# A top-k threshold search of five proportional moves in place of seven halvings, and the next batch's transposes moved into the last shared down step

## The diff under test

The search makes five moves, each proportional to how far the count is from the middle of the eight ranks. ScalarE's squares of the shared weights become a Gram matrix on TensorE, whose diagonal VectorE sums. Batch 0's x is loaded ahead of the shared weights. GpSimd no longer blends x; two fused operations on VectorE do it. Hidden rows come before the moves of the same step, the moves stand in the first three steps, and the transposes of the masked entries and of z come earlier. Experts 0 to 7 in place of 0 to 5 are split before the last period.

```diff
-HALVINGS = 7
+GAINS = (1.19, 0.80, 0.635, 0.40, 0.22)
+MOVES = len(GAINS)
...
-QUANTILE = 0.524
-GUESS = SHIFT + SPREAD * (QUANTILE - 0.1)
-GUESS_RANGE = SPREAD * 0.75
+QUANTILE = 0.5175
+GUESS = SHIFT + SPREAD * QUANTILE
+DENSITY = N * 0.348 / SPREAD
...
+MIDDLE = TOPK_KEEP - (RANKS + 1) / 2
...
-        AT_STEP = [1, 2, 2, 2]
+        AT_STEP = [1, 2, 2]
...
-        POOL_JOIN, POOL_Z = {2: 0, 3: 4}, {2: 1, 3: 5}
+        POOL_JOIN, POOL_Z = {2: 1, 3: 6}, {2: 2, 3: 7}
...
-        HIGH_AT = {(1, 4): 0, (1, 5): 1, (2, 4): 4, (2, 5): 5}
-        LAST_FIRST = 6
+        HIGH_AT = {(1, 2): 0, (1, 4): 1, (1, 5): 2, (2, 0): 4, (2, 2): 5, (2, 4): 6, (2, 5): 7}
+        LOW_AT = {(1, 3): 0, (2, 0): 4, (2, 3): 5}
+        LAST_FIRST = 8
...
             def load_batch(b):
-                if b == 0:
-                    sp.dma_start(c_in, ctxt[b].rearrange("(t p) d -> p t d", p=P)).then_inc(sm(f"ctx_in{b % 2}"), 16)
+                if b == 1:
                     for a, w in enumerate((sw1, sw3)):
...
-                for t in range(NT):
-                    gp.tensor_scalar(x1[b % 2][:, t, :], x1[b % 2][:, t, :], sc1[:, 0, t:t + 1], sc1[:, 2, t:t + 1],
-                                     ALU.mult, ALU.add).then_inc(sm("blended"), 1)
...
-            def square_shared():
-                act.wait_ge(sm("sw13_in"), 64)
-                for a in range(2):
...
+            def keep_first():
+
+                dve.wait_ge(sm("standard_set"), 1)
+                for t in KEEP_DVE:
+                    dve.wait_ge(sm("sim_made"), t + 1)
+                    dve.tensor_scalar(S[:, t, :], bank(t), sc3[:, RS, t:t + 1], sc3[:, BIAS, t:t + 1], ALU.mult, ALU.add).then_inc(sm("sim_done"), 1)
+
+            def square_shared():
+
+                dve.wait_ge(sm("gram_made"), 1)
+                dve.wait_ge(sm("squared"), 1)
+                link(dve.tensor_tensor(A[:, 1, 0:P], bank(GRAM)[:, 0:P], ident[:], ALU.mult))
+                link(dve.tensor_reduce(wsq[:, 0:1], A[:, 1, 0:P], AX.X, ALU.add))
...
+            def move(b, i):
...
+                gain = GAINS[i] / DENSITY
...
                 for t in dt:
                     follow(dve.tensor_scalar(junk[:, t, :], S[:, t, :], tD[:, t:t + 1], None, ALU.is_ge, ALU.add,
                                              accum_out=cnt[:, t:t + 1]))
+                    if t == 0:
+
+                        dve.wait_ge(sm("tA_set"), MOVES * b + i + 1)
+                        follow(dve.scalar_tensor_tensor(tB[:], middle[:], -gain, tD[:], ALU.mult, ALU.add))
                 settle()
...
-                link(dve.tensor_scalar(okc[:, d], cnt[:, d], float(TOPK_KEEP), -0.5, ALU.is_ge, ALU.add))
-                link(dve.scalar_tensor_tensor(tD[:, d], okc[:, d], GUESS_RANGE / 2 * 2.0 ** -i, tD[:, d], ALU.mult, ALU.add))
+                link(dve.scalar_tensor_tensor(tD[:, d], cnt[:, d], gain, tB[:, d], ALU.mult, ALU.add))
...
             sim_stats(0)
-            stats1(0)
-            start_halving(0)
-            sum_squares(0)
-            for i in range(HALVINGS):
-                halve(0, i)
+            stats1(0, range(NT - 1))
+            keep_first()
+            start_moves(0)
+            for i in range(MOVES):
+                move(0, i)
                 if i == 0:
+                    stats1(0, range(NT - 1, NT))
+                if i == MOVES - 3:
+                    square_shared()
+                    sum_squares(0)
+                if i == MOVES - 2:
                     keep_total(0)
-                if i == HALVINGS // 2:
+                if i == MOVES - 1:
                     scale(0)
...
+                        if b < B - 1 and s == STEPS - 1:
+                            low_z(b + 1)
                         if b < B - 1 or s < STEPS - 1:
                             add_y(b, s - SC)
...
+            pe.wait_ge(sm("sw13_in"), 64)
+            blocks = 2 * KC * FS // P
+            for i in range(blocks):
+                block_of = w13_sb[:, i * P:(i + 1) * P]
+                ins = pe.matmul(bank(GRAM)[:, 0:P], block_of, block_of, start=(i == 0), stop=(i == blocks - 1))
+            ins.then_inc(sm("gram_made"), 1)
+            turn_ctx(1)
             pe.wait_ge(sm("consts_made"), 1)
             total_squares(0, bank(7)[:, 0:1])
-            turn_ctx(1)
             make_g(1)
...
-                        elif s == 8 and b + 1 < B:
-                            shared_down(b, s - SC, range(3))
+                        elif s == 7 and b + 1 < B:
+                            shared_down(b, s - SC, range(4))
                             turn_a(b + 1)
-                            shared_down(b, s - SC, range(3, SC))
+                            shared_down(b, s - SC, range(4, SC))
...
+                        elif s == STEPS - 1:
+                            shared_down(b, s - SC, range(Z_CUT))
+                            turn_z(b + 1)
+                            shared_down(b, s - SC, range(Z_CUT, SC))
...
                 if b + 1 < B:
-                    turn_z(b + 1)
                     if b + 2 < B:
                         similar(b + 2)
```

More of the change, by code:

```diff
@@ L160, in build @@
         halves = sb("halves", [P, BITS + 1])
+        middle = sb("middle", [P, NT])
+        tB = sb("tB", [P, NT])
         mv3 = sb("mv3", [P, NT, 2])
@@ L243, in build @@
         W2_JUNK = 3
-        LAST_CUT = 3
+        GRAM = 5
+        KEEP_DVE, KEEP_ACT = (0, 1), (2, 3)
+        LAST_CUT, Z_CUT = 3, 3
         W2_SQUARED = {5: (0, 1), 6: (2, 3, 4, 5, 6, 7)}
@@ L285, in build, with moves_at @@
         INV_USED = {6: range(0, INV_BUFS), 7: range(INV_BUFS, SLOTS * TT)}
-        def halving_range(s):
+        def moves_at(s):
             return range(sum(AT_STEP[:s]), sum(AT_STEP[:s + 1])) if s < len(AT_STEP) else []
         def counted(b, i):
-            before = sum(len(split_tiles(c)[1]) for c in range(b)) * HALVINGS
+            before = sum(len(split_tiles(c)[1]) for c in range(b)) * MOVES
             return before + (i + 1) * len(split_tiles(b)[1])
@@ L327, in load_batch @@
                     sp.dma_start(x1[b % 2][:, t, :], x[b, t * P:(t + 1) * P]).then_inc(sm(f"x_in{b % 2}"), 16)
+            sp.dma_start(c_in, ctxt[0].rearrange("(t p) d -> p t d", p=P)).then_inc(sm("ctx_in0"), 16)
             load_batch(0)
@@ L334, in _ @@
             sp.dma_start(sw2_sb[0:FS - full * P, full, :], sw2[full * P:FS]).then_inc(sm("sw2_in"), 16)
-            sp.wait_ge(sm("squared"), 3)
             def load_expert(n):
@@ L410, in _ @@
             gp.sem_inc(sm("ident_made"), 1)
+            for t in range(NT):
+                n_act = ACT_TILES[True]
+                const(gp.memset(middle[:, t:t + 1], MIDDLE if t < NT - n_act else MIDDLE - N / 2))
+            gp.sem_inc(sm("middle_made"), 1)
             for i in range(BITS + 1):
@@ L475, in blend @@
                 link(gp.tensor_scalar(sc1[:, 2, :], sc1[:, 1, :], -1.0, None, ALU.mult))
-                link(gp.tensor_scalar(sc1[:, 0, :], sc1[:, 0, :], 1.0, None, ALU.add))
-                for t in range(NT):
-                    gp.tensor_scalar(x1[b % 2][:, t, :], x1[b % 2][:, t, :], sc1[:, 0, t:t + 1], sc1[:, 2, t:t + 1],
-                                     ALU.mult, ALU.add).then_inc(sm("blended"), 1)
+                gp.tensor_scalar(sc1[:, 0, :], sc1[:, 0, :], 1.0, None, ALU.add).then_inc(sm("blend_set"), 1)
             def norm_rows(b):
@@ L490, in _ @@
                     standard(b)
+                    blend(b)
                     if b == 0:
                         norm(0)
-                    blend(b)
                 if b == 2:
@@ L577, in keep_sims @@
             def keep_sims(b):
-                for t in range(NT):
+                for t in range(NT) if b else KEEP_ACT:
                     act.wait_ge(sm("sim_made"), NT * b + t + 1)
@@ L595, in count @@
             def count(b, i):
-                act.wait_ge(sm("tA_set"), HALVINGS * b + i + 1)
+                act.wait_ge(sm("tA_set"), MOVES * b + i + 1)
                 for t in split_tiles(b)[1]:
@@ L612, in turn_z, with square_gate @@
                     act.copy(zT[b % 2][:, 0, k, :], bank(k)).then_inc(sm("zT_high"), 1)
-            def square_shared():
-                act.wait_ge(sm("sw13_in"), 64)
-                for a in range(2):
[L618 to L621, removed]
+            def square_gate():
+                act.activation(A[:, 0, 0:KC * E], gwT[:].rearrange("p k e -> p (k e)"), ACT.Square, accum_out=wsq[:, 1:2]).then_inc(sm("squared"), 1)
             def square_expert(n):
@@ L627, in square_expert @@
                 if n:
-                    act.wait_ge(sm("squared"), 3 + n)
+                    act.wait_ge(sm("squared"), 1 + n)
                 act.activation(w13_in[:, 0], w13_in[:, g + 1], ACT.Square, accum_out=wsq[:, 3 + g:4 + g]).then_inc(sm("squared"), 1)
@@ L670, in _ @@
             keep_g(0)
-            square_shared()
+            act.wait_ge(sm("w_ev"), 2)
+            square_gate()
             keep_sims(0)
-            for i in range(HALVINGS):
```

(101 more changed lines are left out.)

## The program it belongs to

```python
def xattn(h, adj_raw, Wq, Wk, gamma_raw):      # h = ctx, adj_raw = layernorm(x)
    ...
    sim = jnp.einsum('bhnd,bhmd->bnm', Q, K) / (jnp.sqrt(jnp.float32(d)) * H)
    k = max(1, int(n * TOP_K_RATIO))           # 153 of 512
    topk_vals = jax.lax.top_k(sim, k)[0]
    threshold = topk_vals[:, :, -1:]
    sparse_mask = (sim >= threshold).astype(sim.dtype)
    A_learned = jax.nn.sigmoid(sim) * sparse_mask
    A_learned = (A_learned + jnp.swapaxes(A_learned, -1, -2)) * 0.5
    gamma = jax.nn.sigmoid(gamma_raw)
    return (1.0 - gamma) * adj_raw + gamma * A_learned

x = x + xattn(ctx_512, layernorm(x), Wq, Wk, gamma_raw)
# mixture of 8 experts of width 352, 2 per token, and a shared one of width 704
x = x + ffn(layernorm(x), gate_w, w1, w3, w2, sw1, sw3, sw2)
```

## Where the time went without the edit

| what | us |
| --- | --- |
| median of 3 runs | 599.69 |
| the profiled execution, its own time | 596.67 |
| the profiled execution, its span in the trace | 594.9 |
| TensorE matmuls (PE) busy | 528.8 (89%) |
| VectorE (DVE) busy | 456.1 (77%) |
| ScalarE (ACT) busy | 322.3 (54%) |
| GpSimd (POOL) busy | 221.8 (37%) |

### Its profile

How to read it: one execution, slowest core, us unless ns; L and a number is a source line. 1 busy time by engine, 2 the same in 40 slices (tenths; PEclk the granted TensorE clock), 3 DMA queues, 4 the chain that set the end, 5 groups by cost and what they waited for, 6 DMA issues and landing times.

```text
span 594.9 us, 10422 instructions
## 1 busy us (share of the span) xinstructions
PE 528.8 (89%) x2915; PEld 300.1 (50%) x2916; DVE 456.1 (77%) x1067; ACT 322.3 (54%) x552; POOL 221.8 (37%) x332
## 2 busy tenths in 40 slices
PE   7128999989999989989896999999999999999970
PEld 4017643444444534444363566666666666666630
DVE  2698789868888889879995578787787787887860
ACT  2872256994662556353395455555555555555530
POOL 2433250505152533420003145454554554555432
PEclk9559999989999999989999999999999999999995
DMA  7992102133000500070083235445454454454432
GB/s 249 367 396 98 72 19 81 66 117 114 1 1 18 195 0 2 0 248 1 1 317 108 72 57 91 85 77 97 74 86 90 71 88 88 74 91 83 62 45 35
DMA packets 32718, 57.01 MB, mean 96 GB/s; under 512 B 3624, under 2 KB 14120, under 8 KB 32688
## 3 DMA queue, kind: packets, MB, share of 16 engines
q0 software_dynamic: 8736, 20.45, 20.0%
q1 hardware_dynamic: 22368, 35.41, 16.9%
q10 hardware_dynamic: 1584, 0.79, 0.5%
HBM read 37.77 MB, written 18.87 MB: 95 GB/s over the span
## 4 chain that ended last, share of the span: by engine, by line
PE 58%; DVE 16%; ACT 12%; issue 5%; DMA 4%; POOL 2%; SPq 1%; ACTq 0%; POOLq 0%; DVEq 0%
PE ps L1500 23%; PE ps L1518 12%; PE ps L1402 8%; PE ps L1387 5%; ACT w_sb L629 3%; ACT ps L639 3%; PE ps L1414 3%; PE ps L1392 3%; DVE junk L829 3%; PE ps L1509 2%; DMA out<-room,ridx 2%; DMA w_sb<-in_L_ffn_sw 2%; DVE w_sb L977 2%; DVE arena L983 1%; ACT room L583 1%
## 5 line engine op out<-in xcount | busy, mean ns | idle before, releaser
L1500 PE MATMUL ps<-w_sb,room 128*128 x936 | 147.5, 314 | 4.5 <-DVE room L1159 4.5
L1500 PEld LDWEIGHTS ps<-w_sb,room 128*128 128x128 f16 x936 | 91.7, 98 | 59.2 <-issue 5.6
L1154 DVE SCALAR_TENSOR_TENSOR sw_sb<-arena,scl,sw_sb 128x1536 f16<-128x1536 f16 x39 | 71.0, 1820 | 47.9 <-ACT sw_sb L747 47.9
L535 POOL DMA_INDIRECT out<-room,ridx x39 | 63.9, 1638 | 96.4 <-issue 78.0
L1402 PE MATMUL ps<-sw_sb,arena 128*128 128x512 f32 x192 | 90.3, 609 | 3.4 <-DVE arena L997 3.4
L747 ACT ACTIVATE sw_sb<-arena,scl 128x1536 f16 x39 | 61.4, 1576 | 44.9 <-PE ps L1518 42.7
L1387 PE MATMUL ps<-arena 128*128 128x512 f16 x352 | 81.2, 383 | 3.8 <-DVE arena L997 3.8
L1518 PE MATMUL ps<-sw_sb,room 128*128 128x512 f16 (+1 forms) x351 | 82.2, 379 | 1.3 <-DVE room L1148 1.3
L1402 PEld LDWEIGHTS ps<-sw_sb,arena 128*128 128x128 f32 x192 | 33.4, 189 | 52.5 <-issue 48.4
L522 POOL DMA_INDIRECT room<-z_rows,gidx x39 | 40.9, 1048 | 43.4 <-POOL gidx L516 29.0
L1387 PEld LDWEIGHTS ps<-arena 128*128 128x128 f16 x352 | 34.2, 99 | 45.2 <-DVE arena L997 4.8
(11 more groups left out here) (213 smaller groups left out, 838.4 us busy)
## 6 DMA issues: line engine op xcount, KB each, us to landing
w_sb<-in_L_ffn_w SPq DMA_DIRECT2D x16, 704.0 KB, 7.2
arena<-in_L_ffn_w SPq DMA_DIRECT2D x7, 768.0 KB, 7.9
out<-arena SPq DMA_DIRECT2D x17, 256.0 KB, 2.1
arena<-in_x SPq DMA_DIRECT2D x16, 256.0 KB, 6.8
z_rows<-room SPq DMA_DIRECT2D x4, 1024.0 KB, 5.6
w_sb<-in_L_ffn_sw SPq DMA_DIRECT2D x2, 1280.0 KB, 8.3
sw_sb<-in_L_ffn_sw SPq DMA_DIRECT2D x1, 1280.0 KB, 11.4
room<-in_ctx ACTq DMA_DIRECT2D x3, 256.0 KB, 2.9
```

The source lines that it names most:

```text
L535: gp.indirect_dma_start(out=out[:], out_offset=bass.IndirectOffsetOnAxis(ap=ridx[par][:], axis=0), in_=ysb[par], in_offset=None, compute_o ...
L1154: dve.scalar_tensor_tensor(w2hl[par][:, 1], w2_v[:, bass.ds(e, 1), :, :].rearrange("p a c n -> p (a c) n"), scl[:, 2, 0:1], w2hl[par][:, 0 ...
L1500: ins = pe.matmul(bank(EH + 2 * par + a)[:, 0:FI], zgT[par][:, hz, k, :], w13_v[:, bass.ds(e + E * a, 1), k, hw, :].rearrange("p a i -> p ...
```

## Expected

TensorE was taken as nearly always busy from about 80 us to the expert loop at 325 us, after a serial 66 us start; 3 us (start) plus 12 (waits) make 15, so 599.69 becomes about 584.5 us, range 576 to 594.

## Timing with the edit

New time over old: 0.9732, so faster.

The changed kernel takes 584.07 us (median of 4 runs, 580.86 to 585.14) against 600.36 us (median of 4 runs, 595.67 to 602.13): a ratio of 0.9732, 95% interval 0.9663 to 0.98. The profiled executions have spans of 579.1 and 594.9 us, a difference of 15.8.

What follows compares the result with a forecast made beforehand.

Steps and rivals of the forecast that it cites:

- The start: Serial chain of the first 66 us: fewer, earlier counting rounds offer 8.8 us, the Gram wait eats most; 3 us won.
- the pass: Sum of squares on TensorE in the start: 44 fp32 matmuls, two passes each, 0.189 us a pass, 16.6 us.
- TensorE's waits: In the periods, waits for hidden rows, z and first expert rows total 13.6 us; 12 counted as won.
- The moves in the periods: Two moves fewer in each period save VectorE and ScalarE work mostly hidden behind TensorE; no separate gain in the sum.
- The transposes inside the last shared down step: In the periods, they cover the copy of z; part of the 12 us of waits won.
- The experts' split: Two fewer experts are left for the last period; part of the 12 us of waits won.
- The recount: One row's count missing the eight-rank window sends a batch into 92 VectorE counts, 63 us, giving about 647 us.

Runs made afterwards that it cites:

- half the Gram: The changed kernel with the Gram matrix over 22 of the 44 blocks, so half of the sum of squares is left out: 578.76 us, ratio to before 0.9671.

## Review

### Why the prediction was right, point by point

The main cause: the change shortens the serial stretches in which TensorE has nothing to do, and the largest part that was run alone is the shorter search. With five moves alone in the old kernel the span fell by 8.1 us, of the 15.8 of the whole change: 4.3 in the start and 3.45 in the first period. With everything else but the five moves and the new places of masking and z, the span fell by 9.4 us: 4.0 in the start, 3.4 in the last period, 1.1 and 1.0 in the first and third. These two do not add, since in the start either one alone gives nearly all: both together gave 4.8.

The sum. Forecast were 15 us, 3 in the start and 12 behind it; by the span it was 15.8, 4.8 and 11.0. The forecast time of 584.5 us met 584.07, but in part by luck: the start was taken 1.8 us too small, the waits in the periods about 4 us too large (8.1 us of idle time went, not 12), and about 3 us came from a term that the forecast did not have, TensorE doing the same work in less time at a higher granted clock: 1.9 in the periods and 1.1 in the expert loop, whose code was not changed.

The start. The forecast was that the Gram matrix (the sum of squares moved to TensorE) would make VectorE wait and eat 5.8 of the 8.8 us that fewer rounds and earlier counts offer. The mechanism is right, and it ate 4.0: VectorE waited 4.0 us for it, with half the Gram the masking pass began another 4.3 us earlier, and with seven moves it began at 35.1 us as with five. The mis-sized term is the pass: 0.133 us was measured, 88 in 11.73 us, where 0.189 was taken from the weight loads of other fp32 matmuls. The Gram's own weight loads have a median of 0.192 us in the record, so they overlap, and the length of one load is not the distance between two passes. The Gram ended at 29.4 us, not 35, so 4.8 us were won and not 3.

TensorE's waits. The forecast was that 12 of the 13.6 us which TensorE waited for hidden rows, z and the first expert rows would go. By these rows 5.8 went and 7.8 are left. The wait for hidden rows before shared up went (3.8 to 0.2) and the gate's 1.9 went, the wait before shared down grew (3.4 to 5.0) and 2.6 of 4.5 are left before the experts. TensorE's idle time over all four periods, with waits that the forecast did not list, fell by 8.1, from 16.5 to 8.4 us. More than idle time came back: TensorE's clock. Stretches of the kernel before that hold or follow a wait (stretch in us, its length, busy time of TensorE, its weight loads, VectorE, ScalarE and GpSimd, granted clock, DMA share and GB/s):

```profile
128.00:134.00 6.00, 4.03 (x18) 3.17 (x16) 2.49 (x6) 5.89 (x10) 0.00 (x0) 0.72 0.70 254
255.00:262.00 7.00, 5.11 (x70) 3.52 (x69) 5.06 (x11) 2.22 (x5) 2.59 (x1) 0.84 0.82 281
325.00:331.00 6.00, 5.85 (x29) 3.63 (x30) 1.03 (x6) 0.64 (x2) 1.75 (x4) 0.74 0.17 46
```

and the stretches of the same work in the changed kernel:

```profile
119.00:125.00 6.00, 4.90 (x24) 2.73 (x23) 1.91 (x4) 5.89 (x11) 0.00 (x0) 1.00 0.23 87
244.00:250.00 6.00, 6.00 (x69) 3.85 (x69) 3.96 (x7) 2.15 (x5) 1.95 (x1) 1.00 0.24 89
310.00:315.00 5.00, 4.59 (x30) 3.23 (x31) 1.50 (x9) 0.80 (x2) 1.96 (x4) 1.00 0.19 54
```

At 0.72, 0.84 and 0.74 of full speed before, at 1.00 after. The kernel before's first 16 up matmuls of batch 3 took 4.87 us where the same ones elsewhere take 3.6, and the experts' first 24 show the same, 5.17 against 3.75: this covers the 1.1 us by which the untouched expert loop became shorter. The Trainium skill ("TensorE: Matmul & The Clock Gate", Part 1) says that a gate lets the array run at full or half rate, 2.4 or 1.2 GHz, by how busy TensorE has been; these stretches agree, as means between the two levels.

The moves in the periods. The forecast said that two moves fewer are "mostly hidden behind TensorE". This step was wrong for the first period. There ScalarE counts two of the four tiles and also squares all sixteen of the experts' weight matrices ahead of its part of z, so two rounds fewer let z and the products behind it come 3.45 us earlier with five moves alone. It was right for periods 2 and 3 of the old order (0 and 0.8 us with five moves alone). In the changed order the masking comes a step earlier and has no slack: seven moves cost 4.0 and 4.4 us there, and with masking and the transposes of z at their old places period 2 took 61.34 and period 3 59.33 us, no more than 0.4 above five moves with the transposes of z at their old place (61.63 and 58.92). So five moves are also what makes the earlier masking possible.

The transposes inside the last shared down step. They were counted as covering the copy of z. In the profiled execution with them put back behind the step, the gate's wait of 1.9 us was back, in period 3 alone, and the span was 1.2 us longer, in periods 3 and 4. In the first two periods the next similarity products stand between the transposes and the gate, and TensorE waited 0.7 us at most. That this part wins time is not shown: over four executions that kernel's median was 581.92 us, against 584.07 for the whole change.

The experts' split. The end of period 4 in the kernel before, in the chain of waits, after the last square of w2 (L639):

```profile
316.21 0.73 ACT ps L639 x2
...
317.69 1.37 ACT w_sb L658
...
319.08 1.70 DVE w_sb L977
...
320.86 1.48 ACT w_sb L658
...
322.36 1.68 DVE w_sb L977
324.04 0.61 DVE room L1159
```

Two pairs of scaling (L658) and split (L977), 6.4 us, stand in front of the first row's split (L1159). TensorE at that time in the kernel before and in the changed one:

```profile
319.64 0.60 PE L1414 MATMUL ps<-ident,room 128*128 128x128 f32 x4
...
325.15 5.17 PE L1500 MATMUL ps<-w_sb,room 128*128 x24 [3.27 <-DVE room L1159]
```

```profile
308.32 0.60 PE L1437 MATMUL ps<-ident,room 128*128 128x128 f32 x4
...
310.41 3.75 PE L1532 MATMUL ps<-w_sb,room 128*128 x24 [1.37 <-DVE room L1180]
```

From the row's transposes to the first expert matmul it took 5.51 us before and 2.09 after: 3.4 of the 4.15 us of period 4. With the old layout of the split put back, period 4 took 65.78 us, 5.4 more, but periods 2 and 3 together were 3.3 us shorter. Of the 5.4, 1.94 are a wait that came of a fall of the granted clock to 0.62 in that execution, so the layouts are about level, and the medians, 583.29 and 584.07 us, say the same: this part moved work, and that it won time is not shown. The 1.0 us lost in period 2 has this cause: it is 60.41 us with the old layout, 61.82 with the new.

The recount, named as the strongest way to slower, did not happen: it would have added VectorE work, and VectorE's busy time fell by 19.8 us.

What stays open: in period 3, 2.8 us shorter, the gate's wait of 1.9 us and one of 2.4 us for hidden rows before shared up went and 1.2 us before shared down came; how much of this is the order of hidden rows and moves was not isolated. Nor were x loaded first, the Gram in place of ScalarE's squares, and the blend moved from GpSimd to VectorE run alone.

### What to carry to other kernels

Two changes that shorten the same serial chain don't add when a third piece of work ends later than either: find what would end last once each is gone, here a Gram matrix that starts when the weights land. A slot that is free in one order of the work can be on the path in another, so a saving "hidden behind TensorE" is to be priced in the new order. A wait of TensorE can cost more than its length, since what follows may run at a lower granted clock.

### What the runs showed of the hardware that was not expected

An fp32 matmul of 128x128 by 128 columns, which the trace records as two passes, ran at 0.133 us a pass when 88 stood back to back, less than the 0.189 us that the profile records for one fp32 weight load elsewhere. The 0.133 is a mean of two levels: from 18.9 to 21.9 us, after 4.1 us of waiting and 1.2 us of work, the granted clock was 0.52 and a pass came every 0.207 us; from 23 to 29 us it was 1.00 and a pass came every 0.111. By an estimate from these, all 88 at the higher level would have taken 9.8 us and not 11.73, so the clock cost the start about 2 us.

And the same wait of 1.48 us, after the same work, was followed by a granted clock of 0.63 over 8 us in one execution, with half the Gram, and of 1.00 in another; it moved a period by 2.9 us. Of clock transitions the Trainium skill ("TensorE: Matmul & The Clock Gate", Part 1) says "it's run-variable", for the start of a kernel; here it is seen in the middle of one.
